# Graph attention with seven rotating half-chunks of marks, seven probability tiles and the entity mean added by TensorE

## The chip, the core and the metric

The kernel runs on one core of a Trainium2 chip. The metric is device time of one execution in microseconds, the median of several runs. The engines are named as in the profile: PE (TensorE) multiplies matrices, PEld is its loading of weights, DVE (VectorE) and ACT (ScalarE) work on elements, POOL (GpSimd) and SP (SyncE) mainly issue DMAs here.

## The reference

One graph attention layer with residual and layer norm, for 8192 items and 8192 entities with 64 features:

```python
Wh = item_embs @ W;  We = entity_embs @ W
scores = (Wh @ a1)[:, None] + (We @ a2)[None, :]
e = jnp.where(scores > 0, scores, 0.2 * scores)
e = jnp.where(adj > 0, e, -9e15)
h = jax.nn.softmax(e, axis=1) @ entity_embs + item_embs
x = layernorm(x + elu(h))
```

`item_embs` is x. A row of `adj` without a mark gives every entity the same weight, so the mean of the entities.

## The kernel before, in words

Items are cut into 8 blocks of 1024 (8 rows on each of 128 partitions), entities into two sides of 4096. A **unit** is one block against one side: 16 units, `u = 2 s + side`. A unit has 32 **tiles** of 128 entities by 1024 items, and its marks (the int32 matrix `adj`, cast to bf16 by the load) come in two **chunks** of 2048 columns, each of two **half-chunks** of 1024.

What one tile goes through: the scores are written to PSUM, by ACT (`relu`, L375, one of two banks `act_ps`) or for the six tiles in `BY_DVE` by DVE (`write`, L562, the one bank `dve_ps`); PE adds shift and mask with 32 small matmuls of marks against `shift_diag` (`turn_marks`, L787); ACT takes the exponent into one of `RING` = 8 tiles of `probs` (`exp`, L385, or L388 from DVE's bank); PE multiplies it with the entities (`weighted`, L802) and, pair of tiles by pair, sums the probabilities (`counted`, L814). `exp` waits until the pair that holds the tile it overwrites has been counted. `pieces_by` spreads PE's products over steps 3 to 33 of a unit, one or two per step; step t of PE begins with the mask of tile t + 1.

Beside this, DVE prepares the next unit: it turns loaded marks into small numbers (`clean`, L475, two rows of a half-chunk), takes each row's greatest score over the marked entities (`maximum`, L484, over half a chunk for rows 0 to 3 and over a whole one for rows 4 to 7), and from these makes the shift (`guard`, L516 to L528). A unit's `shift_diag` must be there before PE masks its first tile. DVE also closes each block: `read_first`, `join`, `add_first`, `elu_and_mean`, `variance`, `normalise`, in the two units after the block's last. An empty row is found in `join` (`e_flag`) and gets the mean in `add_first` (L607, L609).

The order on each engine is the order of the code; semaphores tie the engines. POOL issues the loads of marks. The place of a half-chunk is free when PE has masked its last tile: `pool.wait_ge(masked, ...)`, then two loads of 1 MB (four rows each). Marks lie in three chunks, so a load goes into the place of the half-chunk six before it.

The opening: entity scores from `ent` and W, the weights of all items (`w_of_items`), then chunk 0 and 1 row by row (`clean_row`, `row_max`; rows 5, 7, 9, 11, 13, 15 of the 16 are cleaned by ACT), loaded in eight pieces of two rows. The first half of chunk 2 is loaded behind them, the second half only after the mean of the entities is formed, as its place holds that step's operands.

## Time and profile before

| what | us |
|---|---|
| median of 3 runs | 1149.13 (1147.91 to 1153.13) |
| the profiled execution's own time | 1149.66 |
| its span | 1147.9 |
| PE busy | 988.1 (86%) |
| DVE busy | 1026.9 (89%) |
| ACT busy | 1025.3 (89%) |
| POOL busy | 128.8 (11%) |
| DMA, mean | 131 GB/s |

Busy is time in which the engine executes; the span runs from the first to the last instruction. A release ("<-PE act_ps L787") names the work that ended an engine's idle time. Names leave out buffer numbers: `act_ps` stands for both banks.

### The profile page before, as it was taken

The page shows a single profiled execution, that of the slowest core. Times are in us where ns is not written, and L with a number is a line of the kernel's source. Part 1 is how long each engine was busy: PE and PEld are TensorE (multiplying, and loading weights), DVE is VectorE, ACT ScalarE, POOL GpSimd, SP SyncE. Part 2 cuts the span into 40 slices and gives each one's busy share as a digit, 9 for nine tenths or more (in the row PEclk, how much of TensorE's full clock was granted, in tenths as well). Part 3 has the DMA queues.
Part 4 walks back from the last instruction along what each step waited for, and adds up shares of the span by engine and source line. Part 5 has one row for each costly group of instructions (what it writes and reads, how often), then busy time and mean ns, then how long its engine had stood idle before and what let it go on. Part 6 is the DMA issues. An engine that isn't in the chain of part 4 may idle for free.

```text
span 1147.9 us, 49251 instructions
## 1 busy us (share of the span) xinstructions
PE 988.1 (86%) x22888; PEld 492.9 (43%) x22888; DVE 1026.9 (89%) x1503; ACT 1025.3 (89%) x989; POOL 128.8 (11%) x151
## 2 busy tenths in 40 slices
PE   3328989899999989989998999899898989989993
PEld 2113444444444445546444445444454444445441
DVE  7979988999999998999998999999989999999224
ACT  3469999999999999999989999999999999899992
POOL 3001101110111012101110112111011111110000
PEclk8659999999999999999999999999999999999997
DMA  9996788668786788678678778877697677873000
GB/s 217 223 188 103 130 147 141 113 121 148 136 166 116 142 140 162 112 144 142 116 154 149 127 125 158 151 120 133 122 184 129 117 130 140 158 123 65 3 21 10
DMA packets 77917, 150.01 MB, mean 131 GB/s; under 512 B 10960, under 2 KB 11024, under 8 KB 77584
## 3 DMA queue, kind: packets, MB, share of 16 engines
q0 software_dynamic: 65536, 134.23, 67.6%
q1 hardware_dynamic: 12176, 12.63, 3.6%
q8 instruction: 179, 2.93, 1.0%
q14 instruction: 26, 0.21, 0.1%
HBM read 278.94 MB, written 2.13 MB: 245 GB/s over the span
## 4 chain that ended last, share of the span: by engine, by line
PE 38%; DVE 23%; issue 16%; DMA 11%; ACT 10%; POOL 1%; SPq 0%; POOLq 0%; ACTq 0%; DVEq 0%
PE h_ps L802 18%; DVE junk L484 11%; DMA marks<-in_adj_dram 10%; PE den_ps L814 10%; PE act_ps L787 8%; ACT probs L385 7%; DVE dve_ps L562 4%; DVE marks L475 3%; PE dve_ps L787 2%; ACT act_ps L375 2%; DMA ent_sb<-n_L_gnn_entity_embs_dram 1%; PE dve_ps L834 0%; POOL marks L280 0%; DVE y_a L611 0%; DVE y_a L606 0%
## 5 line engine op out<-in xcount | busy, mean ns | idle before, releaser
L484 DVE CUSTOM_DVE_ANT_0 junk<-v_bcast,marks 128x2048 bf16<-128x2048 bf16 (+1 forms) x376 | 585.6, 1606 | 2.1
L802 PE MATMUL h_ps<-probs,ent_sb 128*32 128x512 f32 x4096 | 530.4, 594 | 4.2 <-issue 4.1
L385 ACT ACTIVATE probs<-act_ps,v2k_col 128x1024 f32<-128x1024 f32 x416 | 458.1, 1101 | 48.0 <-PE act_ps L787 47.4
L375 ACT ACTIVATE act_ps<-w_bcast,v_col 128x1024 f32<-128x1024 f32 x416 | 465.0, 1118 | 10.5
L787 PEld LDWEIGHTS act_ps<-shift_diag,marks 128*32 128x32 bf16 x13312 | 241.3, 97 | 318.4 <-issue 165.6
L787 PE MATMUL act_ps<-shift_diag,marks 128*32 128x128 bf16 x13312 | 286.3, 221 | 99.0 <-ACT act_ps L375 47.7
L814 PE MATMUL den_ps<-probs,ones_f 128*32 128x512 f32 x2048 | 281.9, 592 | 1.7 <-issue 1.4
L289 POOL DMA_DIRECT2D marks<-in_adj_dram x120 | 102.8, 861 | 894.8 <-PE act_ps L787 847.9
L802 PEld LDWEIGHTS h_ps<-probs,ent_sb 128*32 128x32 f32 x4096 | 130.8, 110 | 139.1 <-issue 117.0
L475 DVE TENSOR_SCALAR marks<-marks 128x2048 bf16<-128x2048 bf16 x240 | 157.3, 707 | 32.1 <-DMA marks<-in_adj_dram 32.0
L562 DVE TENSOR_SCALAR dve_ps<-w_bcast,nv_col,vk_col 128x1024 f32<-128x1024 f32 x96 | 129.0, 1344 | 24.7 <-ACT probs L388 23.0
L814 PEld LDWEIGHTS den_ps<-probs,ones_f 128*32 128x32 f32 x2048 | 68.4, 110 | 78.7 <-issue 69.3
L388 ACT ACTIVATE probs<-dve_ps 128x1024 f32<-128x1024 f32 x96 | 97.3, 1014 | 2.4 <-PE dve_ps L787 2.4
L787 PE MATMUL dve_ps<-shift_diag,marks 128*32 128x128 bf16 x3072 | 65.3, 220 | 16.8 <-DVE dve_ps L562 12.1
L787 PEld LDWEIGHTS dve_ps<-shift_diag,marks 128*32 128x32 bf16 x3072 | 50.9, 97 | 21.6 <-DVE dve_ps L562 15.5
L834 PEld LDWEIGHTS dve_ps<-ident_f,hsum 128*128 128x128 f32 x128 | 19.0, 188 | 52.2 <-issue 50.3
L343 ACT ACTIVATE marks<-marks 128x2048 bf16<-128x2048 bf16 x6 | 11.5, 1910 | 23.1 <-DMA marks<-in_adj_dram 23.1
L834 PE MATMUL dve_ps<-ident_f,hsum 128*128 128x128 f32 x128 | 31.1, 325 | 1.0 <-DVE dve_ps L573 1.0
L484 DVE DVE_READ_ACCUMULATOR2_ANT vmax_part<- 128x1 f32 x376 | 30.8, 82 | 0.0
L312 POOL TENSOR_TENSOR e_rstd<-e_a,minus_half 128x8 f32<-128x8 f32 x8 | 18.2, 2274 | 110.7 <-DVE e_a L632 110.6
L568 DVE COPY den_sb<-den_ps 128x512 f32<-128x512 f32 x16 | 11.0, 685 | 18.1 <-PE den_ps L814 18.1
L528 DVE TENSOR_TENSOR shift_diag<-ident_b,e_round 128x1024 bf16<-128x1024 bf16 x16 | 19.5, 1218 | 0.0
(99 smaller groups left out, 265.6 us busy)
## 6 DMA issues: line engine op xcount, KB each, us to landing
marks<-in_adj_dram POOLq DMA_DIRECT2D x128, 1024.0 KB, 13.5
w_bcast<-w_kept_rows SPq DMA_DIRECT2D x8, 512.0 KB, 11.2
ent_sb<-n_L_gnn_entity_embs_dram SPq DMA_DIRECT2D x4, 512.0 KB, 6.9
probs<-in_x_dram SPq DMA_DIRECT2D x1, 2048.0 KB, 11.0
x_now<-in_x_dram SPq DMA_DIRECT2D x8, 256.0 KB, 9.2
out_dram<-y_b SPq DMA_DIRECT2D x8, 256.0 KB, 7.5
marks<-in_L_gnn_a_dram SPq DMA_DIRECT2D x2, 0.2 KB, 2.3
w_kept_rows<-w_rows SPq DMA_DIRECT2D x1, 32.0 KB, 6.0
```

The lines of the kernel that those rows point to most:

```text
L289: pool.dma_start(marks[slot(g)][:, half * HN:(half + 1) * HN, h * HC:(h + 1) * HC], adj_rows[:, rows:rows + HN, at:at + HC])\
L375: nc.scalar.activation(act_ps[n % 2][:, :], w8_bcast[:, s % 2, :], ACT.Relu, bias=v8_col[:, j:j + 1]).then_inc(act_written, 1)
L385: nc.scalar.activation(probs[:, t % RING, :], act_ps[nth_of_act(u, t) % 2][:, :], ACT.Exp, bias=v2k_col[:, j:j + 1]).then_inc(exp_done, 1)
L388: nc.scalar.activation(probs[:, t % RING, :], dve_ps[:, :], ACT.Exp).then_inc(exp_done, 1)
L475: nc.vector.tensor_scalar(piece, piece, 0.0, NEAR, ALU.is_le, ALU.add).then_inc(cleaned, 1)
L484: nc.vector.tensor_tensor_reduce(out=junk[:, n % 2, 0:width], in0=v_bcast[:, first:first + width], in1=marks[slot(g)][:, b, at:at + width] ...
L528: nc.vector.tensor_tensor(shift_diag[:, u % 2, :, :], ident_b[:, :].rearrange("p (o n) -> p o n", o=1).broadcast_to([P, NB, P]), e_round[: ...
L562: nc.vector.tensor_scalar(dve_ps[:, :], w8_bcast[:, s % 2, :], nv8_col[:, j:j + 1], vk_col[:, j:j + 1], ALU.max, ALU.add).then_inc(dve_wri ...
L787: mm = nc.tensor.matmul(bank[k * G:(k + 1) * G, b * P:(b + 1) * P], marks[slot(g)][:, b, at:at + G], shift_diag[:, u % 2, b, :], start=Fal ...
L802: mm = nc.tensor.matmul(h_ps[h * F + k * G:h * F + (k + 1) * G, :], ent_sb[:, j, k * G:(k + 1) * G], probs[:, t % RING, h * HB:(h + 1) * H ...
L814: mm = nc.tensor.matmul(den_ps[at:at + G, :], ones_f[:, 0:G], probs[:, (2 * pair + i) % RING, h * HB:(h + 1) * HB], start=(pair == 0), sto ...
L834: nc.tensor.matmul(dve_ps[:, b * P:(b + 1) * P], hsum[:, b * P:(b + 1) * P], ident_f[:, :], start=(b == 0), stop=True, skip_group_check=True)
```

## The change

Marks lie in one tile of seven half-chunk places, and the half-chunk `hc` goes to place `hc % 7`; a load follows the masks of the half-chunk seven before it. Chunk 0 is loaded in eight pieces of one row, chunk 1 in half-chunks of four rows each (before: both in pairs of rows), and half-chunk 4 behind them without a wait. Where a chunk begins in place 6, its two halves are not neighbours: rows 4 to 7 then get two half-width maxima each, and `guard` sets the extra places back to `LOW`. `probs` has seven tiles and is indexed over all units. The mean, scaled by 2^-90, is added to the turned sums by one matmul of one row (`put_mean`) and the same 2^-90 to the counts, so `e_flag` and the two steps with the mean go. In the last unit eight tiles are written by DVE. The copy of the counts and the memset are two functions now, and for the last unit the memset comes first. Some small tiles share memory with others (`w8_rows`, `w8_col`, `v_col` in `hsum`; `y_c` is `y_b`).

```diff
-    SLOTS = 3
+    SLOTS = 7
-    RING = 8
+    RING = 7
+    BY_DVE_LAST = 2, 13, 16, 19, 22, 25, 28, 30
...
-        marks = [sb(f"marks{i}", [P, NB, QC], bf16) for i in range(SLOTS)]
+        marks = sb("marks", [P, SLOTS, NB, HC], bf16)
...
+        def slot(g, h):
+            return (2 * g + h) % SLOTS
+        def whole(g):
+            return slot(g, 0) + 1 < SLOTS
...
-            for g in range(UC):
-                for pair in range(HN):
-                    load_rows(g, pair)
-            pool.wait_ge(v_step, 2 * NC)
-            for h in range(2):
-                load_columns(2, h, 0)
+            for b in range(NB):
+                pool.dma_start(marks[:, 0:2, b, :], adj_rows[:, b, 0:QC].rearrange("p (h m) -> p h m", h=2))\
+                    .then_inc(row_loaded[b], 16)
+            for half in range(2):
+                for h in range(2):
+                    load_columns(1, h, half)
+            for half in range(2):
+                load_columns(2, 0, half)
             pool.wait_ge(pro_pe, 3)
             pool.wait_ge(pro_dve, PRO_DVE + 1)
-            for h in range(2):
-                load_columns(2, h, 1)
...
+            for hc in range(5, SLOTS):
+                for half in range(2):
+                    load_columns(hc // 2, hc % 2, half)
+            for hc in range(SLOTS, NU * UC * 2):
+                pool.wait_ge(masked, (hc - SLOTS + 1) * (CT // 2))
+                for half in range(2):
+                    load_columns(hc // 2, hc % 2, half)
...
             def clean_row(q):
                 g, b = divmod(q, NB)
-                dve.wait_ge(adj_loaded[slot(g)][b // 2], 16)
-                piece = marks[slot(g)][:, b, :]
+                if g == 0:
+                    dve.wait_ge(row_loaded[b], 16)
+                else:
+                    for h in range(2):
+                        dve.wait_ge(adj_loaded[slot(g, h)][b // HN], 16)
+                piece = marks[:, 2 * g:2 * g + 2, b, :]
...
                 for b in rows:
-                    maximum(g, b, 0, QC, passes_before(g) + HN + b)
+                    if whole(g):
+                        maximum(g, b, 0, 2, n + b)
+                    else:
+                        for h in range(2):
+                            maximum(g, b, h, 1, n + 2 * b - HN + h)
...
-                chained(nc.vector.tensor_tensor(y_b[:, :, :], mean_ent[:, :, :].broadcast_to([P, NB, F]),
-                                                rows_of(e_flag[:, :, :]), ALU.mult), epi_step, n + 11)
-                chained(nc.vector.tensor_tensor(y_a[:, :, :], y_a[:, :, :], y_b[:, :, :], ALU.add), epi_step, n + 12)
...
                 write(u, 5)
+                for i in range(6, len(by_dve(u))):
+                    write(u, i)
...
             clear_den(NU - 1)
+            keep_den(NU - 1)
             join(NS - 1)
...
+            def put_mean(u):
+
+                pe.wait_ge(cleared, u + 1)
+                nc.tensor.matmul(dve_ps[:, 0:HB], ones_f[0:1, :], mean_ent[0:1, :, :].broadcast_to([1, NB, F]),
+                                 start=True, stop=True, skip_group_check=True)
...
                     products(u, t)
+                    if u and t == TURN_AT[0]:
+                        put_mean(u - 1)
                     if u and t in TURN_AT:
                         turn(u - 1, TURN_AT.index(t))
...
+            put_mean(NU - 1)
             products(NU - 1, UT)
```

DVE before, where an even unit closes a block (`den_both`, `wd`, `e_flag`, `wr` are small columns, the rows of 128x512 are steps over a block's features):

```order
L589 TENSOR_TENSOR e_a<-wd 128x8
L590 TENSOR_SCALAR e_flag<-e_a 128x8
L591 TENSOR_TENSOR e_b<-e_a,e_flag 128x8
L592 RECIPROCAL e_a<-e_b 128x8
L593 TENSOR_TENSOR wr<-weight,e_a 128x16
L596 TENSOR_TENSOR y_a<-dve_ps,wr 128x512
L562 TENSOR_SCALAR dve_ps<-w_bcast,nv_col,vk_col 128x1024
L604 TENSOR_TENSOR h_first<-h_first,wr 128x512
L606 TENSOR_TENSOR y_a<-y_a,h_first 128x512
L607 TENSOR_TENSOR y_b<-mean_ent,e_flag 128x512
L609 TENSOR_TENSOR y_a<-y_a,y_b 128x512
L611 TENSOR_TENSOR y_a<-y_a,x_now 128x512
```

DVE in the changed kernel, the same place:

```order
L620 TENSOR_TENSOR e_a<-wd 128x8
L621 RECIPROCAL e_b<-e_a 128x8
L622 TENSOR_TENSOR wr<-weight,e_b 128x16
L625 TENSOR_TENSOR y_a<-dve_ps,wr 128x512
L590 TENSOR_SCALAR dve_ps<-w_bcast,nv_col,vk_col 128x1024
L633 TENSOR_TENSOR h_first<-h_first,wr 128x512
L635 TENSOR_TENSOR y_a<-y_a,h_first 128x512
L637 TENSOR_TENSOR y_a<-y_a,x_now 128x512
```

Two small and two wide steps are gone from DVE; what follows them (the next maxima, the scores of tile 17) moves up.

PE before, at the very end of the last unit (`h_ps` are products, `den_ps` counts, then the first turn):

```order
L787 MATMUL act_ps<-shift_diag,marks 32x128 x32
L802 MATMUL h_ps<-probs,ent_sb 32x512 x4
L814 MATMUL den_ps<-probs,ones_f 32x512 x4
L802 MATMUL h_ps<-probs,ent_sb 32x512 x8
L814 MATMUL den_ps<-probs,ones_f 32x512 x4
L834 MATMUL dve_ps<-ident_f,hsum 128x128
```

PE in the changed kernel, the same place:

```order
L818 MATMUL act_ps<-shift_diag,marks 32x128 x32
L833 MATMUL h_ps<-probs,ent_sb 32x512 x4
L845 MATMUL den_ps<-probs,ones_f 32x512 x4
L833 MATMUL h_ps<-probs,ent_sb 32x512 x4
L862 MATMUL dve_ps<-mean_ent,ones_f 128x512
L833 MATMUL h_ps<-probs,ent_sb 32x512 x4
L845 MATMUL den_ps<-probs,ones_f 32x512 x4
L870 MATMUL dve_ps<-ident_f,hsum 128x128
```

The mean's matmul has come in between the last two products; in the other units it stands right ahead of the first turn.

## Rows read from the trace of the kernel before

**Rows 1.** Windows: length, PE, PEld, DVE, ACT, POOL busy, clock, DMA share, GB/s.

```profile
78.40:1064.10 985.70, 902.63 (x21276) 450.04 (x21268) 932.77 (x1379) 928.45 (x898) 114.74 (x122) 1.00 0.76 134
1064.10:1128.50 64.40, 61.97 (x1424) 27.80 (x1416) 13.13 (x18) 59.41 (x58) 1.66 (x1) 1.00 0.04 11
```

**Rows 2.** Waits of ACT, 78.4 to 1064: total us, times, longest.

```profile
ACT probs L385 <- PE act_ps L787: 46.0, 54, 6.0
ACT hsum L364 <- PE den_ps L814: 4.0, 5, 1.0
ACT probs L388 <- PE dve_ps L787: 2.4, 5, 1.3
```

**Rows 3.** Waits of DVE, 138.9 to 1059.7; DMA issues of the page (us to landing).

```profile
DVE marks L475 <- DMA marks<-in_adj_dram: 24.9, 18, 3.8
...
marks<-in_adj_dram POOLq DMA_DIRECT2D x128, 1024.0 KB, 13.5
```

**Rows 4.** Time order of DVE, closing of a block: start, us, instruction.

```profile
885.78 0.17 DVE L590 TENSOR_SCALAR e_flag<-e_a 128x8 f32<-128x8 f32 x1
...
886.19 0.20 DVE L592 RECIPROCAL e_a<-e_b 128x8 f32<-128x8 f32 x1
...
890.14 0.69 DVE L607 TENSOR_TENSOR y_b<-mean_ent,e_flag 128x512 f32<-128x512 f32 x1
...
891.59 0.69 DVE L611 TENSOR_TENSOR y_a<-y_a,x_now 128x512 f32<-128x512 f32 x1
```

**Rows 5.** Time order, PE's weight loads of the entity mean in the opening.

```profile
34.26 0.19 PEld L764 LDWEIGHTS h_ps<-ent_sb,marks 128*128 128x128 f32 x1 [0.24 <-issue]
...
34.69 0.19 PEld L764 LDWEIGHTS h_ps<-ent_sb,marks 128*128 128x128 f32 x1 [0.24 <-issue]
```

**Rows 6.** Time order of DVE, wide and half-width maxima.

```profile
892.66 2.29 DVE L484 CUSTOM_DVE_ANT_0 junk<-v_bcast,marks 128x2048 bf16<-128x2048 bf16 x1
...
894.87 2.29 DVE L484 CUSTOM_DVE_ANT_0 junk<-v_bcast,marks 128x2048 bf16<-128x2048 bf16 x1
...
900.74 1.22 DVE L484 CUSTOM_DVE_ANT_0 junk<-v_bcast,marks 128x1024 bf16<-128x1024 bf16 x1
...
901.89 1.22 DVE L484 CUSTOM_DVE_ANT_0 junk<-v_bcast,marks 128x1024 bf16<-128x1024 bf16 x1
```

**Rows 7.** Time order of PE and ACT, unit 10 around tile 17.

```profile
767.35 0.63 PE L787 MATMUL dve_ps<-shift_diag,marks 128*32 128x128 bf16 x32 [0.86 <-DVE dve_ps L562]
...
768.67 1.03 PE L814 MATMUL den_ps<-probs,ones_f 128*32 128x512 f32 x8
...
768.92 1.01 ACT L388 ACTIVATE probs<-dve_ps 128x1024 f32<-128x1024 f32 x1
```

**Rows 8.** Time order of DVE and ACT in the opening; DVE's waits there.

```profile
29.38 1.29 DVE L469 TENSOR_SCALAR marks<-marks 128x2048 bf16<-128x2048 bf16 x2
...
48.67 0.68 DVE L469 TENSOR_SCALAR marks<-marks 128x2048 bf16<-128x2048 bf16 x1
...
54.82 0.69 DVE L469 TENSOR_SCALAR marks<-marks 128x2048 bf16<-128x2048 bf16 x1 [1.04 <-DMA marks<-in_adj_dram]
...
65.27 1.91 ACT L343 ACTIVATE marks<-marks 128x2048 bf16<-128x2048 bf16 x1 [1.04 <-DMA marks<-in_adj_dram]
...
73.40 0.19 DVE L516 TENSOR_REDUCE g_a<-vmax_part 128x8 f32<-128x32 f32 x1
...
DVE marks L469 <- DMA marks<-in_adj_dram: 1.4, 2, 1.0
```

**Rows 9.** The line of the first eight loads, issued from 12.3 to 17.5.

```profile
DMA to landing us min/median/max: 12.5/29.4/47.8
```

**Rows 10.** Waits of PE, 1074 to 1128.5.

```profile
PE act_ps L787 <- ACT act_ps L375: 0.4, 2, 0.2
```

**Rows 11.** Time order of DVE and PE behind the last unit.

```profile
1129.27 0.07 DVE L573 MEMSET dve_ps<- 128x8 f32 x1
...
1129.48 0.46 PE L834 MATMUL dve_ps<-ident_f,hsum 128*128 128x128 f32 x2 [0.99 <-DVE dve_ps L573]
```

**Rows 12.** DMA issues of the page: KB each, us to landing.

```profile
marks<-in_L_gnn_a_dram SPq DMA_DIRECT2D x2, 0.2 KB, 2.3
```

More of the change, by code:

```diff
@@ L60, in gat_resnorm_kernel, with by_dve, by_act @@
     COPY_AT = 2
-    def by_act(t):
-        return t not in BY_DVE
+    def by_dve(u):
+        return BY_DVE if u + 1 < NU else BY_DVE_LAST
+    def by_act(u, t):
+        return t not in by_dve(u)
     ND = len(BY_DVE)
     NA = UT - ND
+    TILES_OF_ACT = NU * UT - (NU - 1) * ND - len(BY_DVE_LAST)
     def nth_of_act(u, t):
-        return u * NA + sum(by_act(k) for k in range(t))
+        return u * NA + sum(by_act(u, k) for k in range(t))
     def act_tile(n):
         u, k = divmod(n, NA)
-        return u * UT + [t for t in range(UT) if by_act(t)][k]
+        return u * UT + [t for t in range(UT) if by_act(u, t)][k]
     def pieces_by(step):
@@ L173, in gat_resnorm_kernel @@
         NW = len(wide_ps)
[L175 removed]
+        adj_loaded = [[sem(f"adj_loaded{i}{k}") for k in range(2)] for i in range(SLOTS)]
+        row_loaded = [sem(f"row_loaded{b}") for b in range(NB)]
         const_loaded = sem("const_loaded")
@@ L493, in row_max @@
                     dve.wait_ge(cleaned, q + 1 - sum(k < q for k in BY_ACT))
-                maximum(q // NB, q % NB, 0, QC, q)
+                maximum(q // NB, q % NB, 0, 2, q)
             def passes_before(g):
-                return PIECES + (g - UC) * (MAXES // UC)
+                return PIECES + sum(2 * HN + (HN if whole(k) else 2 * HN) for k in range(UC, g))
             def maxes_of_half(g, h, rows):
@@ L502, in maxes_of_half, with parted @@
                 for b in rows:
-                    maximum(g, b, h * HC, HC, passes_before(g) + h * HN + b)
+                    maximum(g, b, h, 1, passes_before(g) + h * HN + b)
             def maxes_of_rows(g, rows):
                 dve.wait_ge(cleaned, cleaned_by(g, 1, 3))
+                n = passes_before(g) + HN
                 for b in rows:
-                    maximum(g, b, 0, QC, passes_before(g) + HN + b)
+                    if whole(g):
+                        maximum(g, b, 0, 2, n + b)
+                    else:
+                        for h in range(2):
+                            maximum(g, b, h, 1, n + 2 * b - HN + h)
+            def parted(u):
+                return not all(whole(u * UC + c) for c in range(UC))
             def guard(u):
@@ L515, in guard @@
                 dve.wait_ge(maxed, PIECES if u == 0 else passes_before((u + 1) * UC))
+                if any(parted(k) for k in range(u)):
+                    dve.wait_ge(low_again, sum(parted(k) for k in range(u)))
                 chained(nc.vector.tensor_reduce(g_a[:, :], vmax_part[:, u % 2, :, :], AX.X, ALU.max), guard_step, n + 1)
+                for c in range(UC):
+                    if not whole(u * UC + c):
+                        nc.vector.memset(vmax_part[:, u % 2, HN:NB, 2 * c + 1:2 * c + 2], LOW).then_inc(low_again, 1)
                 chained(nc.vector.tensor_scalar(g_b[:, :], g_a[:, :], 1.0 / UNIT, NEAR / UNIT, ALU.mult, ALU.add),
@@ L844, in period @@
                         turn_marks(u + 1, 0)
-                    if t + 2 < UT and not by_act(t + 2):
+                    if t + 2 < UT and not by_act(u, t + 2):
                         turn_marks(u, t + 2)
```

153 lines of the change are left out of this document (71 added, 82 removed).

## The prediction

> **What bounds the kernel now.** I read the windows first, then the waits of the two elementwise engines, then the order of time around single waits. Between ACT's first and last unit, 78.4 to 1064.1, ACT is busy 928.45 and DVE 932.77 of 985.70 us, and PE 902.63 [rows 1]: three engines nearly full, none alone the bound. ACT's idle time there is 46.0 us before an exp that waits for PE's mask and 4.0 before the copy of the sums [rows 2]; 6.0 of the 46.0 is the very first exp, and another 2.4 us stand on exps of the DVE-written bank. So ACT would need 939 us if nothing were late, 62.6 per unit, against 65.7 now. What makes PE late is DVE: in units 1 to 14, DVE waits 24.9 us in 18 places for marks that have not landed [rows 3], and everything behind that wait on DVE (the scores it writes for PE, the row maxima, the shift of the next unit) moves by as much. A load is issued when the last mask of the half-chunk that held its place is done, and a load takes 13.5 us to land [rows 3]. A half-chunk is eight tiles of ACT, 62.6 / 4 = 15.7 us. The chain of waits therefore runs through masks, load, clean, maxima and back.
>
> **Part by part.**
>
> Seven half-chunk places. Each load is asked for one half-chunk, 15.7 us, earlier relative to its use. The longest wait in the units after the first is 3.8 us [rows 3]; so all 18 go, with 12 us to spare, unless the transfers themselves are the limit. They move 0.76 of what the DMA engines could in this stretch [rows 1], so they are not. DVE: -24.9.
>
> The mean by PE. Per pair of units DVE loses two 8-column steps, 886.19 - 885.78 = 0.41 us, and two 512-column steps, 891.59 - 890.14 = 1.45 [rows 4]: 1.86 us. Seven such pairs end in units 2 to 14: -13.0. DVE is without another gap there, so this is time of the engine that binds. The price is one more f32 matmul of 512 columns per unit on PE, between the products and the first turn of step 5. Nearest row: the mean of the entities in the opening, two instructions 0.43 us apart [rows 5], 0.86 us per matmul. It has one row of weights, so its bounds are about 0.2 and 0.86; I take 0.86. PE is not full in these units (step 5 has one product and not two), and the mask of the next tile has the whole of an exp and a relu to be in time, so here it costs nothing. The Trainium skill (TensorE: Matmul & The Clock Gate, Why this matters for your kernels) has one matmul of 32 rows take the time of 128. By that the upper bound holds; no row here shows a one-row matmul.
>
> Chunks that straddle the ring. Every seventh half-chunk begins a chunk in the last place, so five chunks get eight half-width maxima in place of four wide ones. Wide ones stand 894.87 - 892.66 = 2.21 us apart, half ones 901.89 - 900.74 = 1.15 [rows 6]: 20 x 0.09 = 1.8 us, with five tiny memsets about +2.0 on DVE. Wide maxima now read two runs of 1024 at a stride. At worst each costs what two halves cost, 0.09 us more for some hundred, +9; I take nothing, since the cleans already read marks as two runs, and keep the 9 for the range.
>
> Seven probability tiles. This is the part that takes. An exp may now overwrite only if the pair of tiles six and seven back is counted. Before, it was seven and eight, or eight and nine. Behind a DVE-written tile ACT does two exps in a row, and that is where it comes first. In unit 10 the masks of tile 17 wait 0.86 us for DVE's scores, the count of pair 10, 11 begins at 768.67 and takes 1.03, and exp 17 starts at 768.92 [rows 7]. With eight tiles this exp needs pair 8, 9 only. With seven it would have waited until 769.70, 0.8 us. The cause there is again DVE's scores, which come late behind the maxima and the epilogue. With DVE 1.5 to 3 us earlier the count ends about 0.9 sooner and exp 17 starts on time. I hold back 2 us over all units for it; bounds are 0 and 0.8 twice per unit (tiles 13 and 17), 24 us.
>
> Sum for units 0 to 14: -24.9 - 13.0 + 2.0 + 2.0 = -33.9, say -34. ACT allows it: 46.4 us of idle less 34 leaves 12, 0.8 per unit. Unit 0 holds no wait of size for DVE after the change, but ACT paces it already, so I give nothing there.
>
> The opening. Row-by-row loading of chunk 0 shortens nothing that is waited for: DVE starts its first clean at 29.38, after the weights of all items, and its cleans of the opening wait for marks in two places only, 1.4 us in all, both in chunk 1 [rows 8]. Chunk 1 is loaded otherwise too. Before, a load held two rows of both halves; now one load holds four rows of one half, so row 8 needs the load that ends where the second pair ended before. DVE cleans row 8 at 48.67 and then takes row 7's maximum; the second pair of chunk 1 landed at 54.82 [rows 8]. So DVE stands 6.1 us. Going on by the steps of 0.61 and 2.21: row 8's and 10's work is done at 64.9, row 12 needs the last load, which still lands at 65.27 [rows 8], then one clean (row 12), max 11, max 12, the mean (0.7), clean 14, max 13, 14, 15: 65.27 + 2 x 0.6 + 5 x 2.21 + 0.8 = 78.4. Before, that point was 73.40 [rows 8]. ACT cleans row 13 at 65.27 and row 15 four us later, done at 73.1, in time. ACT's first exp thus comes 5.0 us later: **+5.1** with the new step of scaling the mean. In return the second half of chunk 2 is loaded without that wait, and DVE's 5.6 us in unit 0 goes, but ACT paces unit 0. Bounds: 0, if the four loads of chunk 1 end closer together, and +9.
>
> By half-size loads: the Trainium skill (DMA: Bandwidth & Descriptors, Measured) asks for loads of at least 1 MiB, and chunk 0 now comes in eight of half that. In this trace eight queued loads of 1 MB landed 12.5 to 47.8 us after issue [rows 9], 5.8 us apart, so they stream. See rival D.
>
> The last unit. Two more tiles of DVE take about 2 x 1.4 us from ACT, but PE is the bound there: from 1074 on it waits 0.4 us for ACT [rows 10], and of 64.4 us it is busy 61.97 [rows 1]. PE gets 0.86 in step 5 and 0.86 at the end, just ahead of the last product, and can win back 0.4: +1.3; some of the last 0.86 may fall into a wait for the last exp. I take +0.7.
>
> The tail. The first turn waited for a memset behind DVE's copy, 1129.27 to 1129.48 [rows 11]; the memset now goes first, -0.1; and the last pair's epilogue is in the open, -1.86. Together -2.0.
>
> **Sum.** -34 + 5.1 + 0.7 - 2.0 = -30.2. The profiled execution took 1149.66 us, 1.76 over its span, so 1119.5; the median of the runs is 0.5 below it: **1119 us**, 2.6% faster.
>
> **Rivals.**
> A. The transfers, not their issue, set the landings: DMA share 0.76 [rows 1] is high and loads queue. Then the 24.9 stay: 1149.1 - 11 + 5.1 + 0.7 - 2.0 = 1142. Against it: in the same stretch a place waits for masks, not for DMA. This is also the case that the seventh place does not do what it is for.
> B. Slower. With seven tiles ACT outruns the counts at each of the DVE-written tiles 13, 17, 21, 25, 29, because PE itself lags (it is busy 902.63 / 15 = 60.2 us per unit [rows 1] and gets 0.86 more). At 0.8 us each [rows 7], five times in 15 units, +60: 1179. It decides from 2.4 us per unit, three tiles of five. Against it: PE waits for ACT's scores in most steps now.
> C. The same at two tiles per unit: 1119 + 24 - 2 = 1141; at one, 1129. I give 1133 as its middle.
> D. Each half-size load pays a cost of its own. A load of 0.2 KB takes 2.3 us [rows 12]; four more loads ahead of chunk 1 at 2.3 are +9: 1128. The skill's page gives 2.0 us fixed per load, by which it would be +8, 1127. For it speaks nothing but that; queued loads overlap.
> E. Better: ACT idles only 3 us in all, and the opening costs nothing: 1149.1 - 43 + 0.7 - 2 = 1105.
>
> **How the numbers follow.** Forecast 0.58, C 0.16, D 0.06, E 0.10, A 0.05, B 0.05. Range 1107 to 1136: it leaves out B, A, the upper half of C, and half of E. A measurement of this kernel can tell about 0.5%, so faster is below 1143: all but B and half of A, and I keep something for what no row shows: 0.90; within 0.5%: 0.05; slower: 0.05.
>
> **What would show it.** In the profile after: no DVE wait on marks in units 1 to 14; row-maximum groups of 116 wide and 280 half; units of about 63.4 us; ACT's idle in that stretch near 12 us. The guard of unit 0 near 78.5, with one wait of 6 us on DVE before row 8. In the last unit PE without idle. Wrong would be: ACT waits named for the counts (den) on exps, which is B or C; marks waits that stay, A; an opening near 73 or near 83, E or D.

## The result, and the profile of the changed kernel

The changed kernel takes 1162.15 us (median of four runs) beside 1150.89 for the kernel before on the same chip: a ratio of 1.0099, with a 95% interval of 1.0065 to 1.0133. Run again later beside other kernels it came to 1.0078 (1.0052 to 1.0105). It is slower by about 1%, 9 to 11 us, where 30 us less were forecast. The profiled execution has a span of 1159.1 us. From its page, first the busy times, then the chain that ended last:

```profile
PE 1004.9 (87%) x22920; PEld 508.1 (44%) x22920; DVE 1015.8 (88%) x1519; ACT 1024.0 (88%) x987; POOL 128.6 (11%) x155
...
PE 61%; issue 17%; ACT 15%; DMA 4%; DVE 2%; POOL 1%; SPq 0%; POOLq 0%; another core or an unknown queue 0%; ACTq 0%; DVEq 0%
```

VectorE (DVE) has 2% of this chain, TensorE (PE) 61%. The same line of the kernel before, and then of a second profile of the changed kernel (after_again, below):

```profile
PE 38%; DVE 23%; issue 16%; DMA 11%; ACT 10%; POOL 1%; SPq 0%; POOLq 0%; ACTq 0%; DVEq 0%
...
PE 45%; DVE 23%; issue 16%; ACT 11%; DMA 4%; POOL 1%; SPq 0%; POOLq 0%; another core or an unknown queue 0%; ACTq 0%; DVEq 0%
```

Two profiles of one kernel give DVE 2% and 23%, so the chain's shares do not tell what the change did to DVE. The windows answer to [rows 1] (length, then PE, PEld, DVE, ACT, POOL busy, clock, DMA share, GB/s); the first goes from ScalarE's (ACT's) first exp to that of the last unit, the second from there to PE's last sum:

```profile
91.00:1075.00 984.00, 916.99 (x21344) 465.31 (x21340) 921.84 (x1398) 930.61 (x898) 110.04 (x120) 1.00 0.76 134
1075.00:1141.70 66.70, 63.80 (x1428) 28.03 (x1420) 15.89 (x21) 57.34 (x56) 1.66 (x1) 1.00 0.04 11
```

Units 0 to 14 took 984.0 us; before, from its first exp at 77.29, 986.8. So 3 us went there and not 34. The medians say the same: the kernel lost 11.3 us, the first exp comes 13.75 us later, the last unit takes 66.7 us instead of 64.4, and the tail behind it 17.4 instead of 19.4; that leaves the units some 3 us shorter. PE's work in them grew by some 14 us: 916.99 us against 902.63 in [rows 1]. Who waits in the units (waits from 92 to 1060: total us, times, longest), ACT and DVE:

```profile
ACT probs L395 <- PE act_ps L818: 38.8, 39, 7.3
ACT probs L398 <- PE den_ps L845: 5.4, 12, 1.9
ACT hsum L374 <- PE den_ps L845: 3.3, 4, 1.0
ACT probs L398 <- PE dve_ps L818: 1.2, 2, 1.0
...
DVE den_sb L596 <- PE den_ps L845: 20.9, 11, 3.7
DVE den_both L617 <- PE dve_ps L872: 18.6, 7, 3.2
DVE dve_ps L590 <- ACT probs L398: 7.7, 8, 2.8
```

DVE's waits for marks, 24.9 us in [rows 3], are gone, all of them. In their place DVE waits for PE and for ACT. ACT waits for PE for 41 us beside its first exp (7.3), where by [rows 2] it was 46 beside its first (6.0). And PE itself waits, besides for ACT, for nothing that the profile shows ("issue"):

```profile
PE act_ps L818 <- ACT act_ps L385: 35.1, 45, 1.3
PE act_ps L818 <- issue: 13.9, 22, 1.9
PE dve_ps L818 <- issue: 8.7, 10, 1.9
PE h_ps L833 <- issue: 5.6, 8, 1.4
PE den_ps L845 <- issue: 2.8, 3, 1.1
```

The rest of the loss is ahead of the units. DVE's waits and ACT's in the opening (25 to 92 us), and the line of the eight row loads, issued from 12.2 to 17.4:

```profile
DVE marks L483 <- DMA marks<-in_adj_dram: 15.1, 3, 10.3
...
ACT marks L353 <- DMA marks<-in_adj_dram: 35.8, 4, 19.4
...
DMA to landing us min/median/max: 9.9/21.2/34.5
```

The eight loads of 0.5 MB landed from 22.2 to 51.9 us, 4.25 us apart; the 1 MB loads of [rows 9] stood 5.8 us apart. In order of time DVE then stands and goes on:

```profile
62.56 0.69 DVE L483 TENSOR_SCALAR marks<-marks 128x2048 bf16<-128x2048 bf16 x1 [10.29 <-DMA marks<-in_adj_dram]
...
73.93 0.69 DVE L483 TENSOR_SCALAR marks<-marks 128x2048 bf16<-128x2048 bf16 x1 [1.23 <-DMA marks<-in_adj_dram]
...
87.15 0.19 DVE L541 TENSOR_REDUCE g_a<-vmax_part 128x8 f32<-128x32 f32 x1
```

The guard of unit 0 begins at 87.15 and not at 73.40 [rows 8]: 13.75 us, where 5.1 were forecast. It has two parts. The last load that a row of chunk 1 waits for is there at 73.9 instead of 65.27 [rows 8], 8.7 us later. From there to the guard it takes 13.2 us, where it took 8.1 before.

One unit shows what ACT waits for late in a unit. PE and then ACT in unit 8, in order of time:

```profile
678.12 1.06 PE L845 MATMUL den_ps<-probs,ones_f 128*32 128x512 f32 x8
678.97 1.06 PE L833 MATMUL h_ps<-probs,ent_sb 128*32 128x512 f32 x8
679.83 0.65 PE L818 MATMUL act_ps<-shift_diag,marks 128*32 128x128 bf16 x32
...
678.32 1.12 ACT L385 ACTIVATE act_ps<-w_bcast,v_col 128x1024 f32<-128x1024 f32 x1
680.52 1.12 ACT L395 ACTIVATE probs<-act_ps,v2k_col 128x1024 f32<-128x1024 f32 x1 [1.08 <-PE act_ps L818]
```

The scores were ready at 679.4; PE was in its sums until 679.8, without a gap, and only then masked. DVE has no part in it.

### The profile page after: what moved, and what is told of

The parts are those of the page before. It is cut to its first block, busy times and chain, and to the rows that moved or that the text cites. A ratio compares the mean times of both kernels' runs of the same rounds, so it can differ in the third digit from the quotient of the medians.

```text
span 1159.1 us, 49355 instructions
## 1 busy us (share of the span) xinstructions
PE 1004.9 (87%) x22920; PEld 508.1 (44%) x22920; DVE 1015.8 (88%) x1519; ACT 1024.0 (88%) x987; POOL 128.6 (11%) x155
## 4 chain that ended last, share of the span: by engine, by line
PE 61%; issue 17%; ACT 15%; DMA 4%; DVE 2%; POOL 1%; SPq 0%; POOLq 0%; another core or an unknown queue 0%; ACTq 0%; DVEq 0%
PE h_ps L833 29%; PE den_ps L845 15%; PE act_ps L818 12%; ACT probs L395 10%; ACT act_ps L385 4%; DMA marks<-in_adj_dram 4%; PE dve_ps L818 4%; DVE junk L498 1%; DMA ent_sb<-n_L_gnn_entity_embs_dram 1%; POOL marks L321 1%; PE dve_ps L870 0%; ACT probs L398 0%; PE dve_ps L862 0%; SPq L262 0%; POOLq L102 0%
## 5 line engine op out<-in xcount | busy, mean ns | idle before, releaser
L833 PE MATMUL h_ps<-probs,ent_sb 128*32 128x512 f32 x4096 | 539.6, 594 | 5.8 <-issue 5.6
L385 ACT ACTIVATE act_ps<-w_bcast,v_col 128x1024 f32<-128x1024 f32 x414 | 462.7, 1118 | 10.4
L818 PEld LDWEIGHTS act_ps<-shift_diag,marks 128*32 128x32 bf16 x13248 | 245.3, 97 | 309.7 <-issue 168.2
L818 PE MATMUL act_ps<-shift_diag,marks 128*32 128x128 bf16 x13248 | 290.3, 220 | 100.5 <-DVE shift_diag L556 49.1
L498 DVE CUSTOM_DVE_ANT_0 junk<-v_bcast,marks 128x1024 bf16<-128x1024 bf16 x280 | 326.5, 1222 | 1.2
L845 PE MATMUL den_ps<-probs,ones_f 128*32 128x512 f32 x2048 | 285.3, 593 | 2.8 <-issue 2.8
L498 DVE CUSTOM_DVE_ANT_1 junk<-v_bcast,marks 128x2048 bf16<-128x2048 bf16 x116 | 261.1, 2287 | 0.9
L295 POOL DMA_DIRECT2D marks<-in_adj_dram x124 | 106.8, 869 | 891.8 <-PE act_ps L818 833.7
L833 PEld LDWEIGHTS h_ps<-probs,ent_sb 128*32 128x32 f32 x4096 | 136.6, 110 | 145.0 <-issue 123.8
L818 PE MATMUL dve_ps<-shift_diag,marks 128*32 128x128 bf16 x3136 | 68.8, 220 | 9.8 <-issue 8.7
L317 POOL TENSOR_TENSOR e_rstd<-e_a,minus_half 128x8 f32<-128x8 f32 x8 | 14.0, 1751 | 125.3 <-DVE e_a L658 125.2
## 6 DMA issues: line engine op xcount, KB each, us to landing
probs<-in_x_dram SPq DMA_DIRECT2D x1, 2048.0 KB, 10.5
```

The lines of the kernel that those rows point to most:

```text
L295: pool.dma_start(marks[:, slot(g, h), half * HN:(half + 1) * HN, :], adj_rows[:, rows:rows + HN, at:at + HC]).then_inc(adj_loaded[slot(g, ...
L317: pool.tensor_tensor(e_rstd[:, :, :], e_a[:, :, :], minus_half[:, :, :], ALU.pow).then_inc(rstd_ready, 1)
L385: nc.scalar.activation(act_ps[n % 2][:, :], w8_bcast[:, s % 2, :], ACT.Relu, bias=v8_col[:, j:j + 1]).then_inc(act_written, 1)
L498: nc.vector.tensor_tensor_reduce(out=junk[:, n % 2, 0:many, :], in0=v_bcast[:, first:first + many * HC].rearrange("p (h m) -> p h m", h=many),
L818: mm = nc.tensor.matmul(bank[k * G:(k + 1) * G, b * P:(b + 1) * P], marks[:, at_slot, b, at:at + G], shift_diag[:, u % 2, b, :], start=Fal ...
L833: mm = nc.tensor.matmul(h_ps[h * F + k * G:h * F + (k + 1) * G, :], ent_sb[:, j, k * G:(k + 1) * G], probs[:, (u * UT + t) % RING, h * HB: ...
```

## The experiments

Ratios are to the kernel before, run beside it on the same chip; 0.1% is 1.14 us. Code lines are shortened. "Against the changed kernel" means against both its ratios, 1.0099 and 1.0078. For some I also read, from the traces, ACT's idle moments of over 0.15 us between its first exps of units 0 and 15, and put each to what PE did in the 2.5 us ahead: a pause of over 0.25 us put down to issue, a wait for DVE, or no pause at all.

| kernel | units 0 to 14, us | ACT idle | after a PE pause (issue) | PE without pause | after PE's wait for DVE |
|---|---|---|---|---|---|
| before | 986.8 | 46.3 | 15.5 | 29.2 | 1.6 |
| changed | 984.0 | 41.4 | 21.5 | 20.0 | 0 |
| changed, again | 973.1 | 32.0 | 10.4 | 19.2 | 0 |
| e_half | 972.0 | 35.2 | 26.9 | 6.8 | 0.3 |
| e_wide | 997.7 | 41.3 | 0 | 41.3 | 0 |
| e_mean2 | 992.0 | 48.9 | 15.6 | 33.3 | 0 |
| e_epi | 982.0 | 40.5 | 10.4 | 22.0 | 7.9 |
| e_spread | 966.4 | 26.8 | 15.7 | 11.1 | 0 |

What a row leaves over followed a wait of PE for ACT. The first two rows hold the answer in short: already before, DVE stood ahead of 1.6 of ACT's 46 us (in the profile of b_ring7, with the same work on DVE, of 7 of 41). The last column counts only what is direct; a tile that came late from DVE can also leave PE with work to make up for.

**The opening: 1 MB loads.** The first two chunks lie as whole rows and come by row pairs:

```
-  for b in range(NB): pool.dma_start(marks[:, 0:2, b, :], adj_rows[:, b, 0:QC]...)
-  for half in range(2): for h in range(2): load_columns(1, h, half)
+  for g in range(UC): for pair in range(HN):
+      pool.dma_start(rows_in(g)[:, 2 * pair:2 * pair + 2, :],
+                     adj_rows[:, 2 * pair:2 * pair + 2, g * QC:(g + 1) * QC])
```

> The changed kernel with the opening loads of before: the first two chunks lie as whole rows in half-chunks 0 to 3 and come as eight loads of 1 MB by row pairs; the refills of those four buffers wait for a whole chunk of masks. Theory D, each load of half the size pays a cost of its own: the first chunk is there 11 us earlier (41 instead of 52 us), guard of unit 0 ends near 74 to 76 instead of 87.15 us, and the time falls by 10 to 13 us, to 1149 to 1152. Rival, the opening is long because VectorE and ScalarE share the rows otherwise or the tiles lie otherwise: the guard stays over 82 us and the time falls by under 5 us.

Measured 0.9943 (0.9911 to 0.9975), 15 to 18 us less than the changed kernel (the expectation had 10 to 13) and faster than before. DVE has no wait for marks in the opening, and unit 0's shift is made at 73.4 instead of 88.6 us. The loads' line and the windows 22:32 and 32:42:

```profile
DMA to landing us min/median/max: 12.1/28.0/45.8
...
22.00:32.00 10.00, 2.46 (x4) 1.13 (x5) 9.93 (x6) 0.22 (x1) 0.00 (x0) 0.53 1.06 203
32.00:42.00 10.00, 7.90 (x21) 3.20 (x19) 10.00 (x13) 6.05 (x4) 0.00 (x0) 0.96 1.07 211
```

The same windows of the changed kernel, with the DMA engines as busy and much less moved:

```profile
22.00:32.00 10.00, 2.61 (x5) 1.25 (x6) 9.93 (x6) 0.47 (x1) 0.60 (x1) 0.64 1.00 119
32.00:42.00 10.00, 8.88 (x21) 3.53 (x19) 10.00 (x13) 0.15 (x1) 0.00 (x0) 0.85 1.08 155
```

**Size of the load or cut of the rows?** Rows whole, chunk 0 in eight loads of 0.5 MB with packets of 4 KB, chunk 1 by pairs:

```
+  for b in range(NB): pool.dma_start(rows_in(0)[:, b, :], adj_rows[:, b, 0:QC])
+  for pair in range(HN): pool.dma_start(rows_in(1)[:, 2 * pair:2 * pair + 2, :], ...)
```

> The changed kernel with the first two chunks lying as whole rows (as in the run with the 1 MB opening), but chunk 0 still loaded by eight loads of 0.5 MB, one row block each: packets of 4 KB in place of pairs of 2 KB. Theory D, a load pays a cost of its own whatever its packets are: the eight still land about 4.2 us apart, guard of unit 0 ends at 84 us or later, and the ratio to before is that of the changed kernel, 1.006 to 1.010. Theory C, the cut of each 4 KB run into two packets costs it: 2 KB packets of the row loads took 0.215 to 0.261 us, those of chunk 1 0.18 us, packets of 4 KB 0.31 to 0.34 us, so the eight land some 2.6 us apart, the guard ends by 75 us, and the ratio is 0.990 to 0.997.

Measured 1.0017 (0.9986 to 1.0048): between the two. The loads' line and the windows 22:32 and 32:42:

```profile
DMA to landing us min/median/max: 9.5/20.7/32.1
...
22.00:32.00 10.00, 2.23 (x4) 1.13 (x5) 9.93 (x6) 0.68 (x2) 0.00 (x0) 0.66 1.00 134
32.00:42.00 10.00, 9.32 (x21) 3.65 (x19) 10.00 (x13) 1.31 (x1) 0.00 (x0) 0.83 1.06 162
```

Issued from 12.2 to 16.1, they landed 3.8 us apart, where theory D had 4.2 and theory C 2.6. Two of them take 7.6 us where one load of 1 MB took 5.55 (12.1 + 12.1 to 17.3 + 45.8, by seven): a load does pay a cost of its own, as D has it, at 2.0 us for each load more. With the rows cut in two the loads stood 4.25 us apart in the first profile of the changed kernel and 3.96 in its second (22.0 to 49.7), so what the cut adds is 0.2 to 0.5 us a load. The unit's shift is made at 81.0: 7.6 us later than with 1 MB loads, for the size, and 6 to 8 us earlier than in the changed kernel (88.6 and 87.3), for the rest: the cut, and chunk 1 by columns. The Trainium skill (DMA: Bandwidth & Descriptors, Measured) asks for loads of 1 MiB or more, and these traces agree: in the two windows the half-size loads moved 134 and 162 GB/s and the full-size ones of e_pairs 203 and 211, with the DMA engines about as busy.

**Were DVE's waits on marks in the way?** The seventh half-chunk taken back, and with it the chunks that straddle:

```
-    SLOTS = 7
+    SLOTS = 6
```

> The changed kernel with six half-chunks of marks in rotation instead of seven (the memory of three chunks, as before). VectorE waits on marks again, 15 to 30 us. The reading of my prediction, that each of these waits is paid in full: the time rises by 15 to 30 us against the changed kernel, to a ratio of 1.023 or more. Theory T, only what reaches TensorE counts: before, TensorE waited 11.7 us for VectorE's tiles in units 0 to 14, and ScalarE's idle moments followed such a wait for 1.6 us only, so the time rises by 2 to 12 us, to 1.012 to 1.020.

Measured 1.0138 (1.0099 to 1.0178): 4.5 to 7 us more than the changed kernel, with an interval that touches the changed kernel's. Its waits, DVE's and PE's (92 to 1060):

```profile
DVE marks L489 <- DMA marks<-in_adj_dram: 28.7, 20, 3.1
...
PE dve_ps L818 <- DVE dve_ps L590: 1.3, 2, 0.7
```

28.7 us of waits are back on DVE, and PE waits 1.3 us for DVE's tiles (1.4 in after_again, whose DVE waits for no marks there). The reading of my prediction, that each is paid, is refuted. By what way 4.5 to 7 us of them reach the end is not shown.

**The mean on PE.** Left out, doubled, and given to ACT as the bias of its copy:

```
e_nomean:  - put_mean's matmul (first turn starts the bank instead)
e_mean2:   + for _ in range(2): put_mean's matmul
e_bias:    - put_mean;  - act.activation(hsum, h_ps, Copy)
           + act.activation(hsum, h_ps, Identity, bias=mean_col)
```

> The changed kernel without the matmul that puts the mean into the turned bank (the term for rows with no neighbour is left out); its wait stays. It takes one instruction pair and about 0.9 to 1.1 us of TensorE work from each of 16 turns. If TensorE is what is late in steps 5 to 8 of a unit, 8 to 15 us go, to 1147 to 1154. If the mean is hidden there, as my prediction had it, under 3 us.

> The changed kernel with the matmul that puts in the mean issued twice in each turn, with the same result. Taking it out gave 0.7% (a ratio of 1.0026 against 1.0099) or 0.5% (against 1.0078). If one such pair of instructions costs 0.4 to 0.6 us a unit because TensorE has no slack, the time rises by 5 to 9 us against the changed kernel, to a ratio of 1.012 to 1.018; if it is hidden in steps 5 to 8, where TensorE waits for ScalarE, it stays at 1.006 to 1.011.

> The changed kernel with the mean as the bias of ScalarE's copy of the sums in place of the TensorE matmul, and nothing else. ScalarE's copy takes 0.69 us with the bias and 0.60 us without, so 1.4 us go there; TensorE is rid of 0.4 to 0.6 us a unit. If that counts, the ratio is 1.001 to 1.005; if it does not, 1.007 to 1.011.

Measured 1.0026 (1.0000 to 1.0053), 1.0237 (1.0199 to 1.0275) and 1.0027 (0.9994 to 1.0060): 6 to 8 us less without it, 16 to 18 us more with two, 6 to 8 us less by ACT. The windows of units 0 to 14 of e_nomean, and then of e_mean2:

```profile
90.70:1066.60 975.90, 901.58 (x21316) 448.80 (x21310) 924.05 (x1398) 928.33 (x898) 114.94 (x120) 1.00 0.75 135
```

```profile
90.80:1082.80 992.00, 934.01 (x21371) 456.38 (x21364) 922.48 (x1397) 931.50 (x899) 116.73 (x120) 0.99 0.74 132
```

PE's work is 902 us with none, 917 with one and 934 with two of them, 15 and 17 us over 15 units, a little above the 0.86 us apiece that I had taken. So the mean was not free, but the first and the second differ. The last unit shows it plainly: to PE's last sum it took 64.4 us without the mean, 66.7 with it and 70.0 with it doubled (in that unit it is put in twice, in step 5 and at the end). In units 1 to 14, steps 3 to 11, in which the mean stands, took 19.8 us a unit without it, 19.7 with it and 20.6 with it doubled: there was room for one there and none for a second. So 2.2 of the 6 to 8 us are the last unit's; where the other 4 to 6 stand, these profiles do not show. The Trainium skill (TensorE: Matmul & The Clock Gate, Why this matters for your kernels) has one matmul of 32 rows take the time of one of 128. For the single row of the mean this case's traces agree: the two matmuls of the second mean in e_mean2 began 0.43 us apart, as those of 128 rows did in [rows 5].

**The shorter epilogue.** The four operations put back, their results unused:

```
+  chained(tensor_scalar(e_b, e_a, 0.0, None, is_equal));  chained(tensor_tensor(e_b, e_a, e_b, add))
+  chained(tensor_tensor(y_b, mean_ent.broadcast, rows_of(e_b), mult));  chained(tensor_tensor(y_b, y_a, y_b, add))
```

> The changed kernel with the four epilogue operations that the change took from VectorE put back as work whose result is not used: two of 0.41 us and two of about 1.45 us, 3.7 us more of VectorE in every second unit. My prediction's term for them was 13.0 us of the units. If VectorE's work there is paid in full, the time rises by 13 us or more, to a ratio of 1.018 or more. If VectorE has the slack that its waits for TensorE and ScalarE in the changed kernel show (over 30 us in the units), the time rises by 0 to 4 us, all of it in the tail (1.006 to 1.013).

Measured 1.0169 (1.0133 to 1.0204): 8 to 10 us more than the changed kernel, 1.9 of it in the tail. (The 3.7 us of the expectation counted each pair twice: it is 1.86 us every second unit.) DVE was busy 934.9 us in the units, 13.1 more than in the changed kernel, as the prediction had priced it, and 6 to 8 us of that reached the end. In PE's waits (92 to 1060) one stands again that the changed kernel hardly has:

```profile
PE dve_ps L824 <- DVE dve_ps L591: 9.1, 14, 1.4
```

In the kernel before, the same view has

```profile
PE dve_ps L787 <- DVE dve_ps L562: 12.1, 17, 2.2
```

These operations stand close ahead of tiles that DVE writes for PE; a wait for marks stands ahead of cleans and maxima, which are wanted a unit later. That this makes the difference is read from the order of the code; no run tests it.

**The ring of seven alone**, in the kernel before (`RING = 7`, and tiles counted on from unit to unit):

> The kernel before with seven probability tiles instead of eight in rotation. My prediction's term for this was +2.0 us, its rival B +60 us. In the changed kernel ScalarE waited 5.4 us in 12 times for a denominator matmul ahead of a tile of VectorE's, which is this wait. If the smaller ring costs what that row shows, the time rises by 2 to 7 us, to a ratio of 1.002 to 1.006; if the ring is what the change lost in the units (31 us between the predicted and the measured 15 units), 1.015 or more.

Measured 1.0020 (0.9994 to 1.0046), +2.3 us: as forecast, and rival B is out.

**PE with slack.** The denominators' matmuls halved, in the changed kernel and in the one before:

```
-  matmul(den_ps[at:at + G, :], ones_f[:, 0:G], probs[..., h * HB:(h + 1) * HB])
+  matmul(den_ps[at:at + G, 0:HB // 2], ones_f[:, 0:G], probs[..., h * HB:h * HB + HB // 2])
```

> The changed kernel, in which the denominator matmuls stream 256 columns instead of 512 (so half of the denominators are left out; a unit still issues the same number of TensorE instructions, and one more stands once at the start). It takes about 0.28 us of TensorE work from every tile, some 8.9 us from a unit, and nothing from any other engine. Theory 1, TensorE is late next: with VectorE's waits on the marks gone, TensorE has no slack beside ScalarE, and its own idle moments (31.0 us in units 0 to 14 and after, put down to issue) reach ScalarE. Then the units fall from 65.5 to about 63.4 us, what I had predicted, and the time falls by 25 to 35 us, to 1127 to 1137. Theory 2, the waits on marks were hidden all along and ScalarE with its own queue sets the pace: the units stay at 65 or more and the time moves by under 6 us.

> The kernel before, with the same halved denominator matmuls (half of the denominators are left out). Theory 1: VectorE's waits on the marks (24.9 us) and its longer epilogue still hold the units here, whatever slack TensorE has, so it gains much less than the changed kernel does: units of 64.8 to 65.7 us, time 1136 to 1150, and between it and the changed kernel with the same edit the 15 units differ by 20 to 34 us, the term of my sum. Theory 2: both fall alike, or neither; the 15 units of the two differ by under 6 us.

Measured 0.9993 (0.9961 to 1.0025) and 0.9960 (0.9925 to 0.9994): 10 to 12 us less than the changed kernel, and 4.6 less than before. The changed kernel's units came to 972.0 us, those of before stayed at 986.1, with 22.4 us of PE waiting for DVE: 14 us between the two in these profiles. (The medians stand 5.5 us apart and the first exps 14.45, which leaves 9 for the units.) So theory 1 is right in kind and too large in size: PE is busy 836 us in the units, 5.4 us less in each (the expectation's 8.9 was too much), and still they are 64.8 us long, not 63.4. ACT's idle moments with PE at work fell from 20.0 to 6.8 us; those after a pause of PE did not (26.9). PE masks at most a tile or two ahead of ACT, and a pause of 1 to 3 us is longer than that.

**Fewer instructions.** Masks in 8 matmuls of 128 columns instead of 32 of 32, in both kernels:

```
-  for k in range(P // G): matmul(bank[k * G:(k + 1) * G, ...], marks[..., at:at + G], shift_diag[...])
+  matmul(bank[:, ...], marks[..., at:at + P], shift_diag[...])
```

> The changed kernel with the mask matmuls 128 columns wide: 8 in place of 32 for a tile, the same sums. TensorE has then some 21 thousand instructions instead of 45.8 thousand to fetch, at 16 KB for 256 of them. Theory F, TensorE's pauses for instructions reach ScalarE: of ScalarE's 41.4 us of idle moments in units 0 to 14, 21.5 us follow a TensorE pause put down to issue; they fall to 10 us or less, and the time by 8 to 20 us against the changed kernel, to a ratio of 0.993 to 1.003 to before. Rival W, the wide matmuls take longer than the 0.70 us that the 32 small ones take for a tile (their loads of 128 columns are not hidden): TensorE's work rises by 0.2 us a tile or more, and the time by 10 us or more. Rival N, pauses are covered anyway: within 4 us of the changed kernel.

> The kernel before with the same wide mask matmuls. Theory F: 15.5 us of ScalarE's 46.3 us follow a TensorE pause put down to issue; they fall by half or more, and the time by 6 to 15 us, to a ratio of 0.987 to 0.995. Rival W: the time rises by 10 us or more. Rival N: within 4 us of before.

Measured 1.0310 (1.0281 to 1.0338) and 1.0225 (1.0197 to 1.0254): rival W. A tile's masks begin 0.55 us ahead of what follows them, where the small ones took 0.45, and the sums' eight, where masks follow, 0.97 instead of 0.86. But PE's pauses are gone: the only entry of PE's waits from 92 to 1060 is

```profile
PE act_ps L817 <- ACT act_ps L385: 29.6, 48, 1.9
```

and every unit from the second on takes 66.5 to 66.6 us, where those of the changed kernel went from 63.2 to 69.4. This speaks for the pauses as what makes the units uneven. In this form PE's work alone is the bound (it is busy 40.17 of the 40.17 us of steps 12 to 31 of unit 8): the units of b_wide, in which DVE waits 30.0 us for marks, took 1002.6 us, 5 us more.

**Both repairs.** The 1 MB opening and the mean as ACT's bias (the two diffs above):

> The changed kernel with two of its parts done in another way: the opening loads of before (1 MB by row pairs, 18 us less in the run of that alone), and the mean put in by ScalarE as the bias of its copy of the sums, in place of a TensorE matmul (leaving that matmul out took 8.4 us). If the two are independent and the bias costs ScalarE nothing, the sum is 1.0099 - 0.0156 - 0.0073: a ratio of 0.987 to before (0.983 to 0.991). If both gave the same slack to TensorE, or the copy with a bias is longer by over 0.3 us, 0.991 to 0.996.

Measured 0.9940 (0.9916 to 0.9964), faster than both kernels; with the opening alone it was 0.9943. Beside the opening's gain the bias's cannot be told from nothing here, though the profiled units were 3.9 us shorter (972.8 against 976.7).

**And back to six half-chunks and eight tiles:**

> The changed kernel with the 1 MB opening and the mean as ScalarE's bias (ratio 0.994 when run before), and now six half-chunks of marks and eight probability tiles, as before the change. VectorE's waits on marks come back (28.7 us with six half-chunks in an earlier run) and the waits for the ring (5.4 us) go. If the waits on marks are hidden and the ring's are not: 2 to 6 us less, a ratio of 0.989 to 0.993. If the marks' waits count once TensorE has less to do: 0.996 or more.

Measured 1.0170 (1.0117 to 1.0223): 26 us worse, and neither theory's reason. With six places, my rule that the refills of the first four wait for a whole chunk of masks starves the first units. Half-chunk 4, which with seven places comes ahead of the mean, also comes behind it here; the two are not told apart. DVE's waits from 76 to 300, and then to 1084:

```profile
DVE marks L485 <- DMA marks<-in_adj_dram: 35.2, 8, 10.0
...
DVE marks L485 <- DMA marks<-in_adj_dram: 20.1, 16, 2.7
```

Units 0, 1 and 3 took 76.5, 74.2 and 70.1 us; from unit 4 on, with waits of up to 2.7 us, the mean was 65.7, where e_best had 65.0. So here waits for marks of up to 10 us did reach the end; those of 2 to 3 us mostly did not.

**The changed kernel again:**

> The changed kernel itself, beside the others on one chip. The first result gave a ratio of 1.0099 to before (1.0065 to 1.0133); it should come again. Of the 41.4 us that ScalarE was idle in units 0 to 14, 21.5 us followed a TensorE pause put down to issue; if these pauses fall differently in each execution, the units' lengths differ by some us from the first profile, unit by unit, and their sum by up to 10 us.

Measured 1.0078. Its profiled units took 973.1 us, 11 us less than in the first profile, and PE's pauses there came to 18.3 us instead of 30.7. The kernel before, too, took 9 us less beside this run (1141.8) than beside the first result (1150.9). One profile of this kernel is thus no measure of a few us in the units.

**PE's work moved to where it waits.** e_best with the pieces of the sums spread otherwise:

```
-  loads = [UT / (UT + 1) if m in TURN_AT else 2.0 for m in range(HOLD, last)]
+  loads = [1.2 if m in TURN_AT else 2.6 if m < 13 else 2.0 for m in range(HOLD, last)]
```

> The changed kernel with the 1 MB opening and the mean as ScalarE's bias (ratio 0.994 when run before), and TensorE's sums spread otherwise over a unit: 16 in place of 13 of the 48 pieces of about 0.5 us stand in steps 3 to 12, and so three fewer behind. In the traces TensorE is idle for 34 to 41 us in steps 0 to 11 of 14 units, most of it waiting for ScalarE in steps 3 to 10, and ScalarE for 27 to 33 us in steps 12 to 31, two thirds of it while TensorE works without a pause. Theory T, TensorE's work in steps 12 to 31 is the bound: three pieces, 1.45 us, leave those steps in each of 15 units, and 8 to 18 us go: a ratio of 0.978 to 0.988. Rival: the idle moments of ScalarE there come from pauses alone, or steps 3 to 12 become late instead: 0.991 or more.

Measured 0.9845 (0.9804 to 0.9886): 1.5% faster than before, 2.3 to 2.5% faster than the changed kernel. Steps 3 to 11 and then 12 to 31 of unit 8, first of e_best, then of e_spread:

```profile
601.62:621.28 19.66, 17.61 (x428) 8.48 (x432) 16.88 (x27) 19.40 (x20) 1.48 (x2) 1.00 0.84 145
621.28:660.17 38.89, 38.51 (x878) 19.73 (x872) 38.54 (x55) 37.00 (x37) 5.12 (x6) 1.00 0.68 119
```

```profile
596.27:615.92 19.65, 18.86 (x444) 9.02 (x448) 18.39 (x30) 19.39 (x20) 1.48 (x2) 1.00 0.86 149
615.92:653.91 37.99, 36.82 (x864) 19.80 (x860) 37.64 (x54) 37.10 (x38) 5.05 (x6) 1.00 0.69 121
```

In e_best, PE was idle 2.05 us of the early steps, in which ACT is full, and 0.38 of the late ones, in which ACT is not. With the work moved the late steps are 0.9 us shorter and the early ones are not longer. This unit shows it more clearly than most. Over units 1 to 14 PE was idle 2.3 us of the early steps of e_best and 1.3 of the late ones, 1.15 of these in pauses put down to issue. In e_spread it is 0.9 and 1.9, with 1.55 in pauses; the early steps took 19.7 us in both, and the late ones 39.0 instead of 39.2.

## Why the prediction was wrong, point by point

| term | predicted, us | shown |
|---|---|---|
| opening | +5.1 | +13.75: 8.7 for the later landing, 5.1 for the layout |
| waits on marks, straddling chunks | -24.9 + 2.0 | -4.5 to -7 (e_slots6) |
| shorter epilogue, units | -13.0 | -6 to -8 (e_epi, without the tail) |
| mean on PE | 0, and 1.3 in the last unit | +6 to +8, 2.2 of it in the last unit (e_nomean); a second one +16 to +18 |
| ring of seven | +2.0 | +2.3 (b_ring7) |
| last unit, tail | +0.7, -2.0 | +2.3 (the mean's 2.2 in it), -2.0 |

The measured terms, with the last unit counted once, in the mean's, add to 13.75 - 5.75 - 7 + 7 + 2.3 - 2.0 = +8.3 us; the measured difference is 9 to 11. They need not be independent, and the three middle ones are each known to some 5 us.

- **The step that failed first is "What makes PE late is DVE".** The profile had three engines nearly full and I took the one with the visible waits as the cause. DVE's waits on marks delay cleans and maxima of the next unit; PE waited for DVE's tiles 12.1 us in 17 places, and that row, which I did not use, comes near what both of DVE's terms together were worth (10.5 to 15 us, where 38 were forecast). It is a guess and no ceiling: in e_slots6 1.3 us of such waits went with 4.5 to 7. From the windows of [rows 1] I averaged PE over the unit. By steps, in units 1 to 14 of the kernel before, ACT was idle 0.3 us of steps 3 to 11 and 3.1 of the 40.0 us of steps 12 to 31. PE was idle 2.3 us of the early steps, most of it waiting for ACT, and 2.0 of the late ones: 1.0 in pauses put down to issue and 0.8 behind DVE. In the changed kernel it was 1.4 and 1.7, and of the late part nearly all pauses. So late in a unit ACT waits for PE's own work and its pauses. "DVE is without another gap there" was wrong too: beside the marks it waited 7.5 us for PE and ACT (92 to 1060).
- **"Here it costs nothing"** for the mean failed by 6 to 8 us. The price of 0.86 us was near. In steps 3 to 11 there was cover for one, as I had written, and none for a second (e_mean2). The last unit has no cover at all, and the rest of the cost is not located.
- **The opening** was the sum of two things, and I had put the second down as a rival. Rival D's +9 came as 8.7 us of later landing, and the layout's +5.1 as 13.2 us from there to the guard, where the working had 65.27 to 78.4. That D fits so closely is partly luck: its price came from a load of 0.2 KB, and the cut of the rows is in the 8.7 too. What I had against D, that queued loads stream, was true of loads of 1 MB, and says nothing of a cost inside each. Nor is the DMA share of [rows 1] a rate: shares of 1.00 to 1.08 went with 119 to 211 GB/s in the opening.
- **The ring and the tail** were priced from single rows, and held. The last unit was priced too low, at +0.7 for +2.3. The wide maxima that read two runs, kept in the range at up to +9, cost nothing: 2.29 us each, as before.
- **What would have shown it**: the waits for marks are gone, as written; units of 63.4 us were reached only now and then (63.2 to 69.4), and ACT idles 41.4 us (32.0 in after_again) and not 12. The waits named for the counts (5.4 us) were there but small: not C or B.
- **The chances**: all rivals but D priced what I already thought to be the bound. B alone spoke of PE lagging, and only through the ring; none said that PE's own work would take DVE's place, which three engines at over 90% should have suggested. A's sum leaves out one of the two terms of +2.0; with both it is 1144. A chance of 0.05 for slower was far too small.

What stays open: why PE's pauses differ so much from one execution to the next, where in the units the mean's other 4 to 6 us and the marks' 4.5 to 7 us stand, and how the two repairs of e_best overlap.

## What to carry to other kernels

A wait that is long and frequent on one engine is worth only what it delays on the engine that ends last: read that engine's waits for the other one, which here gave 12 us where DVE's own waits and work gave 38, and 10 to 15 were measured. Before an added instruction is called hidden, look at the windows of the very steps in which it stands, of those behind it and of every stage in which it comes again (here the last unit), not at the mean of a stage. Where an engine is full late in a stage and idle early, moving its work can be worth as much as taking work away: here three pieces moved in each unit gave 11 us, and 5.4 us taken from each unit 10 to 12. Effects that exclude nothing of each other (a load's own cost, its layout) are terms of the sum and not rivals.

## What the runs showed of the hardware that I had not expected

- PE pauses for its instructions. Its queue of them is in the page of the changed kernel, and that of e_wide next to it (queue, packets, MB, share):

```profile
q8 instruction: 179, 2.93, 1.0%
```

```profile
q8 instruction: 83, 1.36, 0.4%
```

  Each packet is 16 KB, and all 41 pauses of over 0.25 us put down to issue in the units of the changed kernel ended 2.2 to 2.7 us after such a packet began (26 in the kernel before: 2.2 to 2.5). Of the 168 packets in these units most had no such pause behind them, and with 83 packets in all there was none. That they are fetches of instructions is read from the queue's name and this timing. In the units they came to 16 to 31 us from one profile of these kernels to the next, and to 54 and 65 us where the denominators' matmuls were halved.
- A copy by ACT of 128x512 took 0.60 us, and 0.69 with a bias for each partition.
- Eight loads of 0.5 MB in a row landed 3.8 us apart with packets of 4 KB and 4.25 or 3.96 (two profiles) with packets of 2 KB, loads of 1 MB 5.55; the DMA engines showed as fully busy in each case (shares of 1.00 to 1.08), so a busy share near 1.0 does not say that the transfers move at full rate.
